# Edge tiles of half chunks with one selecting product each, and the last stage as one block with turns and gates one chunk behind

### Which function is being tuned?

```python
xn = _layernorm(x)
# graph part: h = rms(xn) @ W_down; xl = h @ Wl; xr = h @ Wr  (256 wide, 4 heads)
msg = xl[src] + xr[dst]                     # edges and one self loop for each node
e = einsum('ehd,hd->eh', where(msg > 0, msg, 0.2 * msg), att)
alpha = softmax of e over the edges of one dst
out = segment_sum(alpha[..., None] * xl[src], dst) @ W_up
# mix part: linear attention with phi = elu + 1: q, k, v, o of 1024x1024
x = x + out + mix(xn)
# ffn: NVFP4 fake quantisation of rows (blocks of 16) and weights
hidden = silu(gate(_layernorm(x))) * up(_layernorm(x))
x = x + down(hidden)
```

### What does the change do?

The chunks become 20 half chunks (64 and 61 nodes), so there are 332 pairs in 83 groups. `prepare` counts 19 bounds where it counted 9, and puts the high part of xr on partitions 0 to 63 and the low part on 64 to 127 of one tile, by two shifting products for each half chunk; the mask has both halves too, so `score` selects with one product. Row copies of the local indices go to 128 partitions in one DMA. The down product of `prepare` has one PSUM bank where it had two. The forming and turning of the ten graph results moves from the end of `aggregate` into the block of `finish`, between the first chunks. Turns and gates run one chunk behind the projections; quantise_x runs in its own chunk's turn; down is three chunks behind up to the seventh chunk, then two. The last chunk adds its residual on VectorE and is stored without an accumulating DMA.

```diff
+NS, HALF = 2 * NC, 64
-NPAIR = -(-(NT + NC - 1) // GP) * GP
+NPAIR = -(-(NT + NS - 1) // GP) * GP
...
-        ps_down = ps_d, ps_c
+        ps_down = ps_d, ps_d
...
+                def half_rows(c):
+                    pe.wait_ge(s_parts, c + 1)
...
+                    for h in range(2):
+                        for i in range(2):
+                            at = HALF * (1 - i)
+                            t = pe.matmul(ps_c[:, h * HID:(h + 1) * HID], k.shift[0:C, h, at:at + P], k.xr_both[:, i, :],
+                                          start=(i == 0), stop=(i == 1))
+                    t.then_inc(s_tm, 1)
+
+                for i in range(NC + 5):
+                    for lag, stage in ((0, transposes), (2, down), (3, xd_transposes), (5, half_rows), (4, left_right)):
...
+                count(0, NC)
                 low_part(2)
                 rms_scale(1)
+                count(NC, NS - 1)
...
-                        for part in range(2):
-                            m = pe.matmul(ps_x[:, u, q // 2, (q % 2) * HID:(q % 2 + 1) * HID],
-                                          mask_t[:, u, q * TE:(q + 1) * TE],
-                                          xr_flat[:, ds(cs[q] * (2 * HID) + part * HID, HID)],
-                                          start=(part == 0), stop=(part == 1))
+                        m = pe.matmul(ps_x[:, u, q // 2, (q % 2) * HID:(q % 2 + 1) * HID],
+                                      mask_t[:, u, q * TE:(q + 1) * TE], xr_flat[:, ds(cs[q] * HID, HID)], start=True, stop=True)
```

The last stage, TensorE, ScalarE and VectorE in turn:

```diff
+        CLOSE = 6
+        def hidden_of(c):
+            if c <= CLOSE:
+                return [c - 3] if c >= 3 else []
+            return [c - 3, c - 2] if c == CLOSE + 1 else [c - 2]
...
-                for c in range(NC + LATE):
-                    for lag, stage in ((0, projections), (2, turn_x), (3, turn_h), (2, gates), (3, down)):
-                        if 0 <= c - lag < NC:
-                            stage(c - lag)
+                turn_gnn(0)
+                turn_gnn(1)
+                projections(0)
...
+                for c in range(2, NC):
+                    projections(c)
+                    turn_x(c - 1)
+                    for b in hidden_of(c):
+                        turn_h(b)
+                        if b == hidden_of(c)[-1]:
+                            gates(c - 1)
+                        down(b)
+                    if not hidden_of(c):
+                        gates(c - 1)
...
-                    for lag, stage in ((2, copy_x), (3, copy_h), (0, deviation), (2, gate), (3, result), (0, normalise)):
...
+                for c in range(2, NC):
+                    deviation(c)
+                    copy_x(c - 1)
+                    for b in hidden_of(c):
+                        copy_h(b)
+                        if b == hidden_of(c)[-1]:
+                            gate(c - 1)
+                        result(b)
+                    if not hidden_of(c):
+                        gate(c - 1)
+                    normalise(c)
...
-                    for lag, stage in ((0, residual), (1, quantise_x), (0, scale_of), (2, quantise_h)):
...
+                for c in range(2, NC):
+                    residual(c)
+                    if c <= CLOSE:
+                        quantise_h(c - 2)
+                    scale_of(c)
+                    quantise_x(c)
+                    if c >= CLOSE:
+                        quantise_h(c - 1)
+                quantise_h(NC - 1)
+                for half in range(2):
...
+                    v.scalar_tensor_tensor(out=y[:, 1, cols], in0=ps_dn[0:C, half, :], scalar=fs[0:C, 7:8],
+                                           in1=x1[:, (NC - 1) % 3, cols], op0=ALU.mult, op1=ALU.add).then_inc(s_last, 1)
```

More of the change, by code:

```diff
@@ L28 @@
 GP = 4
-NPAIR = -(-(NT + NC - 1) // GP) * GP
+NS, HALF = 2 * NC, 64
+START = [C * (i // 2) + HALF * (i % 2) for i in range(NS)]
+NPAIR = -(-(NT + NS - 1) // GP) * GP
 NG = NPAIR // GP
@@ L47 @@
 EARLY = [KC, 3, 3, 3, 3] + [0] * (NC - 5)
-assert NC * C == N and NJ * PERJ + 1 == NG and NPAIR <= PB * P
+assert NC * C == N and NJ == 8 and NPAIR <= PB * P
 class Tensors:
@@ L182, in local_load @@
     flat = k.local_rows.rearrange("(a r) t -> a (r t)", a=1)
[L183 to L186, removed]
+    sp.dma_start(k.local_bc[:, b % 2, 0:groups, :].rearrange("p g t -> p (g t)"),
+                 flat[:, LB * b * GP * TE:(LB * b + groups) * GP * TE].to_broadcast([P, groups * GP * TE])
+                 ).then_inc(k.s_loc[b % 2], 16)
 def weight_load(sp, a, k, i):
@@ L258, in prepare @@
         scratch = S("scratch", [C, EC])
-        counts = S("counts", [C, NC - 1])
-        bounds = S("bounds", [P, 2, NC - 1])
+        counts = S("counts", [C, NS - 1])
+        bounds = S("bounds", [P, 2, NS - 1])
         pair_iota = S("pair_iota", [P, PB])
         chunk_of = S("chunk_of", [P, PB])
-        chunk_125 = S("chunk_125", [P, PB])
-        cmp9 = S("cmp9", [P, NC - 1])
-        nine = S("nine", [P, NC - 1])
+        first_of = S("first_of", [P, PB])
+        chunk_c = S("chunk_c", [P, PB])
+        odd = S("odd", [P, PB])
+        place = S("place", [P, PB])
+        size_of = S("size_of", [P, PB])
+        cmp9 = S("cmp9", [P, NS - 1])
+        nine = S("nine", [P, NS - 1])
+        iota_64 = S("iota_64", [P, 1])
         tile_of = S("tile_of", [P, PB])
         tile_i = S("tile_i", [P, PB], I32)
-        chunk_i = S("chunk_i", [P, PB], I32)
+        chunk_i = S("chunk_i", [P, 2 * PB], I32)
         rows_d = S("rows_d", [P, PB, TE], I32)
@@ L344, in prepare @@
         s_lst = sem("s_lst", ctx)
+        s_tm = sem("s_tm", ctx)
+        s_tcp = sem("s_tcp", ctx)
         s_crow = sem("s_crow", ctx)
@@ L488, in chunk_counts @@
                     pe.wait_ge(s_cnt, 1)
-                    pe.matmul(ps_c[:, 0:NC - 1], ones[0:C, :], counts[:, :], start=True, stop=True).then_inc(s_cntp, 1)
+                    pe.matmul(ps_c[:, 0:NS - 1], ones[0:C, :], counts[:, :], start=True, stop=True).then_inc(s_cntp, 1)
                 def transposes(c):
@@ L541, in left_right @@
                     t.then_inc(s_lr, 1)
-                for i in range(NC + 4):
-                    for lag, stage in ((0, transposes), (2, down), (3, xd_transposes), (4, left_right)):
+                def half_rows(c):
+                    pe.wait_ge(s_parts, c + 1)
+                    if c:
+                        pe.wait_ge(s_tcp, c)
+                    else:
+                        pe.wait_ge(s_tile, 1)
+                    for h in range(2):
+                        for i in range(2):
[5 more added lines that the diff above has]
+                    for lag, stage in ((0, transposes), (2, down), (3, xd_transposes), (5, half_rows), (4, left_right)):
                         if 0 <= i - lag < NC + (stage is xd_transposes):
@@ L628, in _ @@
                 normalise(4)
-                for i in range(2, NC + 4):
+                for i in range(2, NC + 5):
                     if i == 4:
@@ L639, in _ @@
                         act.dma_start(flat(k.xb_rows), flat(a["x"])).then_inc(k.s_xb, 16)
-                    for lag, stage in ((0, copy_xt), (2, copy_xd), (3, copy_xdt), (4, copy_lr)):
+                    for lag, stage in ((0, copy_xt), (2, copy_xd), (3, copy_xdt), (4, copy_lr), (5, copy_halves)):
                         if 0 <= i - lag < NC + (stage is copy_xdt):
@@ L755, in pair_lists @@
                     for b in range(PB):
-                        q.mark(v.tensor_scalar(local_t[:, b, :], rows_df[:, b, :], chunk_125[:, b:b + 1], None, ALU.subtract))
+                        q.mark(v.tensor_scalar(local_t[:, b, :], rows_df[:, b, :], first_of[:, b:b + 1], None, ALU.subtract))
                     q.wait()
                     q.do(v.tensor_copy(local_b[:, :, :], local_t[:, :, :]))
-                    v.sem_inc(s_local, 2)
+                    v.sem_inc(s_local, 1)
                     q.do(v.tensor_scalar(valid[:, :, :], local_t[:, :, :], 0.0, None, ALU.is_ge))
-                    q.do(v.scalar_tensor_tensor(out=valid[:, :, :], in0=local_t[:, :, :], scalar=float(C), in1=valid[:, :, :],
-                                                op0=ALU.is_lt, op1=ALU.mult))
+                    for b in range(PB):
+                        q.mark(v.scalar_tensor_tensor(out=valid[:, b, :], in0=local_t[:, b, :], scalar=size_of[:, b:b + 1],
+                                                      in1=valid[:, b, :], op0=ALU.is_lt, op1=ALU.mult))
+                    q.wait()
+                    for b in range(PB):
+                        q.mark(v.scalar_tensor_tensor(out=local_t[:, b, :], in0=local_t[:, b, :], scalar=place[:, b:b + 1],
+                                                      in1=valid[:, b, :], op0=ALU.add, op1=ALU.mult))
+                    q.wait()
+                    v.sem_inc(s_local, 1)
                     q.do(v.scalar_tensor_tensor(out=key_t[:, :, :], in0=rows_df[:, :, :], scalar=1.0, in1=valid[:, :, :],
@@ L779, in _, with count @@
```

(161 more changed lines are left out.)

206 lines of the change are left out of this document (99 added, 107 removed).

### What did one profiled run look like?

How to read it: one execution, slowest core, us unless ns; L and a number is a source line. 1 busy time by engine, 2 the same in 40 slices (tenths; PEclk the granted TensorE clock), 3 DMA queues, 4 the chain that set the end, 5 groups by cost and what they waited for, 6 DMA issues and landing times. The chain is left out here.

```text
span 1150.8 us, 16735 instructions
## 1 busy us (share of the span) xinstructions
PE 998.1 (87%) x5061; PEld 805.0 (70%) x5061; DVE 908.1 (79%) x1572; ACT 614.7 (53%) x1378; POOL 393.5 (34%) x399
## 2 busy tenths in 40 slices
PE   2697889999999999999867799999997888999834
PEld 1585779999999999999833577777784344444422
DVE  5875658888888888888886699999984598878892
ACT  3264556666667576666626376777782243234311
POOL 0212777777777777777100000000002000000000
PEclk9799989999999999999977899999997999999966
DMA  9253688888898998988355776877882444223222
GB/s 241 40 190 114 205 252 279 276 267 267 266 283 270 290 290 274 287 273 247 111 206 150 211 231 210 233 236 261 226 247 61 124 111 104 71 72 82 45 34 36
DMA packets 107994, 220.79 MB, mean 192 GB/s; under 512 B 24330, under 2 KB 56675, under 8 KB 107799
## 3 DMA queue, kind: packets, MB, share of 16 engines
q1 hardware_dynamic: 86391, 153.91, 40.6%
q0 software_dynamic: 20064, 56.35, 21.4%
q10 hardware_dynamic: 1456, 9.46, 2.4%
HBM read 157.22 MB, written 73.01 MB: 200 GB/s over the span
## 5 line engine op out<-in xcount | busy, mean ns | idle before, releaser
L983 POOL DMA_INDIRECT score_gath<-xl_rows,misc x324 | 342.7, 1058 | 103.2 <-issue 97.0
L1023 PE MATMUL score_ps_m<-x_hi,score_w_hi 128*128 128x416 f32 (+1 forms) x576 | 209.7, 364 | 1.2 <-DVE score_w_lo L1176 1.2
L1024 PE MATMUL score_ps_m<-x_lo,score_w_hi 128*128 128x416 f32 (+1 forms) x576 | 204.7, 355 | 0.0
L1646 PE MATMUL agg_ps_o<-agg_gath,agg_hot 128*125 128x256 f32 x648 | 186.7, 424 | 20.5 <-DVE agg_hot L1761 20.0
L1025 PE MATMUL score_ps_m<-x_hi,score_w_lo 128*128 128x416 f32 (+1 forms) x576 | 204.1, 354 | 0.0
L1705 ACT ACTIVATE agg_gath<-agg_gath,prob 128x64 f32<-128x64 f32 x648 | 158.3, 337 | 18.9 <-DMA agg_gath<-edge_rows 18.6
L1155 DVE TENSOR_TENSOR score_zb<-score_gath,score_ps_x 128x1024 f32<-128x1024 f32 x81 | 98.8, 1220 | 76.7 <-PE score_ps_x L1006 67.1
L1646 PEld LDWEIGHTS agg_ps_o<-agg_gath,agg_hot 128*125 128x125 f32 x648 | 100.6, 192 | 55.5 <-issue 47.7
L1648 PE MATMUL agg_ps_o<-ext,agg_hot 128*125 128x18 f32 x324 | 118.9, 367 | 0.0
L1023 PEld LDWEIGHTS score_ps_m<-x_hi,score_w_hi 128*128 128x128 f32 x576 | 110.0, 191 | 3.3 <-issue 1.5
L1024 PEld LDWEIGHTS score_ps_m<-x_lo,score_w_hi 128*128 128x128 f32 x576 | 110.1, 191 | 1.1
(11 more groups left out here) (323 smaller groups left out, 1699.7 us busy)
## 6 DMA issues: line engine op xcount, KB each, us to landing
edge_rows<-score_gath SPq DMA_DIRECT2D x81, 520.0 KB, 3.8
agg_gath<-edge_rows SPq DMA_DIRECT2D x81, 520.0 KB, 4.4
local_bc<-local_rows SPq DMA_DIRECT2D x40, 224.0 KB
score_gath<-xl_rows,misc POOLq DMA_INDIRECT x324
xb_rows<-in_x ACTq DMA_DIRECT2D x1, 5000.0 KB, 18.2
phi_c<-phi_rows SPq DMA_DIRECT2D x10, 500.0 KB, 3.9
xb_rows<-in_L_mix_bo POOLq DMA_DIRECT2D x10, 500.0 KB, 7.0
x_bo<-xb_rows SPq DMA_DIRECT2D x10, 500.0 KB
```

The lines of the kernel that those rows point to most:

```text
L983: nc.gpsimd.indirect_dma_start(out=gath[:, g % GS, q, :], out_offset=None, in_=xl_rows, in_offset=bass.IndirectOffsetOnAxis(ap=src_idx[:, ...
L1023: pe.matmul(acc, w_hi[:, i % 2, kk, :], x_hi[:, kk, cols], start=(kk == 0), stop=False)
L1024: pe.matmul(acc, w_hi[:, i % 2, kk, :], x_lo[:, kk, cols], start=False, stop=False)
L1646: pe.matmul(o_flat[0:C, ds(cs[q] * HID, HID)], lhs.bitcast(F32), gath[:, g % GS, q, 0:HID], start=False, stop=False, skip_group_check=True)
```

### How long did it take before?

| what | us |
|---|---|
| median of 3 runs (1148.12 to 1154.04) | 1151.36 |
| profiled execution, its own time | 1152.7 |
| profiled execution, span | 1150.8 |
| busy: PE / DVE / ACT / POOL | 998.1 / 908.1 / 614.7 / 393.5 |
| stretch 288 to 403, 115 us of the scoring stage: busy PE / DVE / ACT / POOL | 115.0 / 96.1 / 75.0 / 89.1 |
| groups scored in that stretch | 21 |
| shortest gather on POOL, and the issue time before it | 0.95 + 0.30 |
| last product of the aggregation ends; first residual of the last stage | 870.8; 892.4 |
| third, fourth and last residual; end | 919.75, 941.1, 1083.2; 1150.8 |
| DVE in the last stage: quantise_x of a chunk / quantise_h of a chunk | 10.6 / 7.8 |

### What happened to the run time?

The edit cost 6.0% of the run time.

The changed kernel takes 1220.71 us (median of 9 runs) against 1151.31 us (10 runs) for the kernel before: 1.0595 times as long, 95% interval 1.057 to 1.0619. The profiled execution took 1221.33 us with a span of 1219.6 us.

The account below looks back on a forecast made before the run. Scoring (TensorE always busy, gathers setting a floor of 5.0 us a group) and the last stage's chunk chains were taken to decide. The sum was 1151 - 20 + 14 + 35 = 1180 us, leaned to 1172 us, range 1135 to 1192.

Parts of the forecast that it names:

- Chunks 25, 29 and 32 to 35 us apart, 45 us more in all: Last stage: 25 us a chunk for the first, 29 for the middle, 32 to 35 for the last; 45 us more.
- Joining the end of the aggregation with the start of the last stage gives nothing lasting, +5 us: Start of the last stage, joined with the aggregation's end: no lasting gain, 5 us more.
- The end, behind the last residual, falls from 67.6 to about 52 us: End of the last stage, after the last residual: from 67.6 to about 52 us, 15 us less.
- 20 us gained in scoring: Scoring: groups of four tile pairs at 5.15 us for 83, against 5.5 us for 81; 20 us gained.
- Preparation +8 us, aggregation +6 us: Preparation: counts, shifting products and longer pipeline cost about 8 us; aggregation: eight more pairs cost 6 us.
- The last step: Whole kernel: from the sum of 1180 us the forecast leaned towards less, to 1172 us, since the chains were worked out.
- The strongest way to the other side: Last stage: chains overlap, 24 us a chunk stays, head and end save 20 us; about 1125 us; chance of faster 0.25.

### Why was the prediction right in its direction and wrong in its size?

Forecast was 1172 us, at most 1192 us; measured were 1220.71 us, 5.95% slower. The sum behind the forecast was 1180 us, 29 us more than before, where 69 us were measured. Of the 40 us between them some 20 lie in scoring, 15 in the last stage and 5 in preparation and aggregation; leaning from the sum to 1172 us added the other 8.

The main cause of the measured time is the last stage: put alone into the kernel before, it took 1196.27 us against 1149.46. Within it the cause is ScalarE's order. Its queue takes the next chunk's deviation, with a table load of 1.28 us, ahead of the copy that TensorE's gates wait for. In seven of the ten chunks TensorE stood idle 4.7 to 5.2 us there, and the gates behind it took 5.2 to 6.5 us, where 3.67 us was usual before. VectorE then waited for normalise, the last in ScalarE's queue: 45.7 us between the third and the last residual, and not at all before. With nothing changed but the order of ScalarE's instructions, the full change fell from 1220.7 to 1177.4 us; with the copies alone moved ahead of the deviation it took 1179.1 us. So some 41 of the 69 us are the copies' place in this one queue; the 2 us that normalise's place might add are within the noise of these runs. The half chunks alone, in the kernel before, cost 17.3 us, and some 11 us are left for the rest of the last stage.

- "Chunks 25, 29 and 32 to 35 us apart, 45 us more in all", because the gates wait for a copy behind the deviation and normalise comes last: right in mechanism, too small. From the third to the last residual it was 216.5 us instead of 163.5, 53 us more. The term that was mis-sized is the gates: I priced them at the 3.67 us of the profile, in which TensorE had idled 1.6 us ahead of them, and they took 6.42 us. In that row the granted clock was 1.00, the 2.4 GHz level; after 4.8 us of idle time it was 0.56, close to the 1.2 GHz level, and 3.67 us at 0.56 of the clock are 6.6 us. The Trainium skill says in "TensorE: Matmul & The Clock Gate", Part 1, that the throttled state is the default and activity releases it; the trace agrees, with those two clocks. That the gates make up these 8 us, and no other part of the chain, was read from the traces and not tried by a run.
- "Joining the end of the aggregation with the start of the last stage gives nothing lasting, +5 us": the third residual came 13.3 us later, counted from the aggregation's last product. The first is 1.7 us earlier; the second chunk's start among turns and copies gives it back and more.
- "The end, behind the last residual, falls from 67.6 to about 52 us": measured 51.1 us.
- "20 us gained in scoring": wrong, and the largest error. Scoring took 0.5 us more. (By its own terms, 81 groups of 5.5 us against 83 of 5.15 us, it is 18 us.) I took the part of a gather's time above 0.95 us for a wait at the start of a group, which would go when TensorE became faster. It did not go: 1069 ns against 1058 ns in the mean. Nor does it lie there: 46 of the 60 gathers over 1.1 us in the kernel before are the third or fourth of their group, 11 the first. With one product a pair in the kernel before, and nothing else changed, the gathers took 447.0 instead of 445.9 us in all, and the 8 us that were won came behind the last one. GpSimd's stream of gathers already set the length of scoring, while TensorE, busy 100% of the time, looked like the limit. The profile before had it: in 115 us of scoring GpSimd was busy 89.1 us and issuing 25.6 us, which leaves no gap. The change made the stream longer by eight gathers, some 11 us, and the shorter tail behind it (12.3 instead of 25.0 us) paid for that. Why a gather takes 1.07 us in the mean and 0.95 us at its shortest was not tried; that the DMA engines, busy 0.87 to 0.91 of that time, hold it up stays open.
- "Preparation +8 us, aggregation +6 us": 13.8 and 4.7 us. The later lists and chunks fit the counts (ten more, not nine) and the shifting products, but that was read from the traces and not tried by a run; nor was the down product's single PSUM bank, which changed with them.
- The last step was leaning from the sum of 1180 us towards less, "since the chains are worked out". The measured time says that the chains were rather too short.

The strongest way to the other side, that the last stage would keep its 24 us a chunk, did not come. It does not come with the better ScalarE order either: from the first to the last residual that kernel needs 224.7 us against 190.8 before, and what it saves behind the last residual (43.8 instead of 67.6 us) does not pay for it. Of those 34 us, 22 are VectorE's work, done earlier (171.7 us busy instead of 149.7), and 12 its idle time. Whether quantising a chunk in its own turn brings the idle time was not tried.

### What carries over to other kernels?

When a stage order moves forward by one chunk, follow each engine's queue in program order, not only the data: a copy that is ready waits behind an instruction for which nothing is ready yet, and whoever needs the copy idles. An engine that is busy 100% need not be the limit; look for a second engine whose stream has no gap (issue plus busy, as the gathers here), and ask what stays if the first becomes free. Price a matmul that will follow a new idle time at both levels of the clock: here the granted clock over the gates was 0.56 behind 4.8 us of idle time, 0.68 behind 2.0 us, and 1.00 behind 1.6 us.

### What did the runs show of the hardware?

- A table load on ScalarE took 1.28 us and, in the rows of the full change, cost no more than that: the instruction before it ended at 1036.86, the load ran from 1036.88 to 1038.16, and the next began at 1038.18. The Trainium skill, "ScalarE: Activation LUTs", What ACT_TABLE_LOAD costs, gives 1283 ns, which agrees, and about 2.66 us with a drain, which these rows do not show.
- Back-to-back indirect gathers of 128 rows of 1040 bytes cost GpSimd 1.25 us at the least (0.95 busy, 0.30 issue) and 1.38 us in the mean: 1.376 us in the kernel before, where TensorE was busy all of the stretch from 173 to 518, 1.380 us in the same kernel with half of the selecting products, 1.381 us with the half chunks, alone or in the full change.
